# Bank order of the query and key groups, and two reorderings of issue, in a linear attention kernel

### What does this kernel compute?

```python
xn = _layernorm(x, axis=-1)
x = x + _L0_attn_ref(xn, Wq, Wk, Wv, Wo, bo) + _L0_ffn_ref(xn, G1_R, ...)
# attention, 16 heads of 64: phi = elu(.) + 1 of q and k
S = S + pk_t[..., :, None] * v_t[..., None, :]
z = z + pk_t
num = jnp.einsum('bhd,bhde->bhe', pq_t, S)
den = jnp.sum(pq_t * z, axis=-1, keepdims=True) + EPS     # out = (num / den) @ Wo.T + bo
# ffn: linear in xn, two complex 512x512 weights unfolded from small factors
out_real = x_real @ W_real.T - x_imag @ W_imag.T + bias_real
out_imag = x_real @ W_imag.T + x_imag @ W_real.T + bias_imag
```

### What was edited?

Three edits. The four banks of the query and key groups are taken in the order bN0, bN1, bP0, bP1 in place of bP0, bP1, bN0, bN1. In the first chunk of a stage, the fourth set of scores and its mask are issued ahead of the sum of keys. In the other chunks the statistics, and in the last chunk of a stage also the normalization of the next one, are issued ahead of the copy of the state.

```diff
-                qk_banks = [bP[0], bP[1], bN[0], bN[1]]
-                qk_guards = [gP[0], gP[1], gN[0], gN[1]]
+                qk_banks = [bN[0], bN[1], bP[0], bP[1]]
+                qk_guards = [gN[0], gN[1], gP[0], gP[1]]
...
                     emit_scores(c, 2)
                     emit_mask(c, 2)
+                    emit_scores(c, 3)
+                    emit_mask(c, 3)
                     emit_Z(c)
                     emit_Zadds(c)
-                    emit_scores(c, 3)
-                    emit_mask(c, 3)
                     emit_SD(c, 0)
                     emit_SD(c, 1)
                     emit_shadow(c)
...
                     emit_SD(c, 0)
                     emit_SD(c, 1)
+                    mm = c // MC + 1
+                    if mm * MC < NCH_:
+                        if c % MC == 2:
+                            g_stats[mm % 2].before_write("dve")
+                            emit_stats_chunk(mm, 0)
+                            emit_stats_chunk(mm, 1)
+                            emit_stats_chunk(mm, 2)
+                        elif c % MC == 3:
+                            emit_stats_chunk(mm, 3)
+                            emit_rstd(mm)
+                            for cc in range(MC):
+                                emit_normalize(mm, cc)
                     emit_shadow(c)
                     next_num = b + 1
-                mm = c // MC + 1
-                if mm * MC < NCH_:
-                    if c % MC == 2:
-                        g_stats[mm % 2].before_write("dve")
-                        emit_stats_chunk(mm, 0)
-                        emit_stats_chunk(mm, 1)
-                        emit_stats_chunk(mm, 2)
-                    elif c % MC == 3:
-                        emit_stats_chunk(mm, 3)
-                        emit_rstd(mm)
-                        for cc in range(MC):
-                            emit_normalize(mm, cc)
```

### What does the profiler show before the change?

The page is one execution under the profiler, slowest core; times in us unless marked ns, Lnnn a source line. Parts: engine busy times, 40 slices in busy tenths (PEclk is TensorE's granted clock), DMA queues, the critical chain, the costliest instruction groups (busy, mean ns, idle before and its releaser), DMA issues.

```text
span 2287.4 us, 33428 instructions; the slowest of 8 cores (2276.8 to 2287.4 us)
## 1 busy us (share of the span) xinstructions
PE 1792.5 (78%) x11792; PEld 911.0 (40%) x11792; DVE 968.6 (42%) x2148; ACT 550.7 (24%) x885; POOL 19.3 (1%) x35
## 2 busy tenths in 40 slices
PE   2555878788888878787887878888787878888787
PEld 1202444444343444444344444434444443444443
DVE  0055433444443444435343344434444444444333
ACT  2432212232212213222122213212221322222120
POOL 2000000000000000000000000000000000000000
PEclk9999889797987889897888979798888978788898
DMA  8301010101101010101101010110101010110000
GB/s 133 45 1 37 20 56 1 56 19 38 37 23 52 19 42 15 54 21 38 38 19 56 1 56 19 38 37 19 56 19 45 12 45 31 38 37 19 29 1 37
DMA packets 23548, 77.82 MB, mean 34 GB/s; under 512 B 2832, under 2 KB 2848, under 8 KB 23392
## 3 DMA queue, kind: packets, MB, share of 16 engines
q1 hardware_dynamic: 9216, 33.56, 4.7%
q10 hardware_dynamic: 9216, 33.56, 4.0%
q0 software_dynamic: 4960, 8.57, 2.6%
HBM read 50.53 MB, written 33.55 MB: 37 GB/s over the span
## 4 chain that ended last, share of the span: by engine, by line
PE 62%; DVE 24%; ACT 7%; issue 5%; DMA 1%; POOL 0%; DVEq 0%; ACTq 0%; POOLq 0%
PE bP L685 12%; PE bN L744 10%; PE bP L530 10%; PE bP L690 10%; PE bN L530 8%; DVE sc_sb L579 4%; DVE out L714 3%; DVE att_tok L640 3%; ACT pk_tok L776 2%; DVE st L453 2%; DVE st L454 2%; PE bT L494 2%; PE bS L565 2%; DVE xn_fm L503 2%; DVE rec_t L639 1%
## 5 line engine op out<-in xcount | busy, mean ns | idle before, releaser
L744 PE MATMUL bN<-wt_Wv,xn_fm 128*128 128x512 bf16 x1024 | 304.6, 464 | 36.2 <-DVE phi_k L543 36.1
L685 PE MATMUL bP<-wt_Wo,att_fm 128*128 128x512 bf16 x1024 | 281.5, 437 | 21.7 <-DVE att_fm L665 21.7
L690 PE MATMUL bP<-wstg,xn_fm 128*128 128x512 bf16 x1024 | 231.5, 379 | 0.0
L635 DVE TENSOR_SCALAR den_t<-bN 128x4 f32<-128x4 f32 x256 | 41.3, 161 | 422.1 <-PE bN L612 392.2
L579 DVE TENSOR_TENSOR sc_sb<-bS,mask 128x512 bf16<-128x512 f32 x256 | 177.0, 691 | 98.0 <-PE bS L565 90.9
L744 PEld LDWEIGHTS bN<-wt_Wv,xn_fm 128*128 128x128 bf16 x1024 | 117.2, 118 | 205.5 <-issue 140.4
L539 ACT ACTIVATE xn_tok<-bP 128x512 bf16<-128x512 f32 x128 | 76.6, 598 | 482.8 <-PE bP L530 400.6
L685 PEld LDWEIGHTS bP<-wt_Wo,att_fm 128*128 128x128 bf16 x1024 | 110.3, 110 | 180.0 <-issue 98.6
L756 ACT CAST v_sb<-bN 128x512 bf16<-128x512 f32 x128 | 75.1, 587 | 344.5 <-PE bN L744 342.5
L690 PEld LDWEIGHTS bP<-wstg,xn_fm 128*128 128x128 bf16 x1024 | 100.2, 98 | 120.8
L714 DVE TENSOR_TENSOR out<-bP,x 128x512 f32<-128x512 f32 x128 | 88.5, 691 | 140.9 <-PE bP L698 135.5
(11 more groups left out here) (103 smaller groups left out, 1817.1 us busy)
## 6 DMA issues: line engine op xcount, KB each, us to landing
x<-L_attn_x SPq DMA_DIRECT2D x64, 512.0 KB, 4.5
y<-out ACTq DMA_DIRECT2D x64, 512.0 KB, 4.3
wstg<-L_attn_Wq POOLq DMA_DIRECT2D x4, 512.0 KB, 11.5
wstg<-L_attn_Wk POOLq DMA_DIRECT2D x4, 512.0 KB, 21.5
wstg<-L_attn_Wv POOLq DMA_DIRECT2D x4, 512.0 KB, 9.1
wstg<-L_attn_Wo POOLq DMA_DIRECT2D x4, 512.0 KB, 8.9
ident<-c_ident POOLq DMA_DIRECT2D x1, 32.0 KB, 6.7
mask<-c_mask POOLq DMA_DIRECT2D x1, 32.0 KB, 6.7
```

The lines of the kernel that those rows point to most:

```text
L685: K.pe(lambda e, ic=ic, bk=bk: e.matmul(bP[bk][:, :], att_fm[:, ic, :], wt["Wo"][:, ic, 512 * bk:512 * (bk + 1)], start=(ic == 0), stop=Fa ...
L690: K.pe(lambda e, kc=kc, bk=bk, cmb2=cmb2: e.matmul(bP[bk][:, :], xn_fm[:, kc, 128 * cmb2:128 * (cmb2 + 1)], m_sb[:, kc, 512 * bk:512 * (bk ...
L744: K.pe(lambda e, kc=kc, bk=bk, cm=cm: e.matmul(bN[bk][:, :], xn_fm[:, kc, 128 * cm:128 * (cm + 1)], wt["Wv"][:, kc, 512 * bk:512 * (bk + 1 ...
```

### How fast was the old version?

| | before |
|---|---|
| time, median of 3 | 2291.1 us (2290.29 to 2438.77) |
| profiled execution | 2288.98 us, span 2287.4 us |
| PE, matmuls | 1792.5 us, 78% of the span |
| DVE | 968.6 us, 42% |
| ACT | 550.7 us, 24% |
| mean granted TensorE clock, by core | 0.864 to 0.868 |
| chain that ended last | PE 62%, DVE 24%, ACT 7%, issue 5% |

### What was expected?

TensorE was taken to set the pace where the change acts; two waits saved 36 + 11 = 47 us, 2291 - 47 = 2244 us, and a little for the clock gave 2242 us, with 2222 to 2264 us for 8 times in 10.

### Faster or slower?

The kernel now needs 2.2% less time.

The kernel after the change takes 2245.38 us (median of 8 runs, 2239.24 to 2250.82); the ratio to the kernel before is 0.9784, with a 95% interval of 0.9767 to 0.9802, so it is 2.2% faster. The kernel before took 2290.29 to 2298.40 us beside it, so some 49 us were saved. The forecast was 2242 us, 49 us under the 2291 us that it started from. Runs in which the cores of a whole die took over 1% longer with a lower TensorE clock are left out of every ratio here; three runs that are kept, of 2346.76 to 2348.72 us in experiments 4 and 6, show the same on a smaller scale.

A forecast was written before the change was run, and what follows sets the result against it.

The forecast's parts named there:

- the strongest way to end slower: Value matmuls at half clock: three more such stretches in each of 16 stages cost 80 us, giving 2324 us.
- sum of two waits: TensorE's waits at the values, 36 us, and at the first query group, 11 us: 47 us saved.

The follow-up runs named there:

- experiments 4 and 6: 4: bank order alone plus first chunk's values in bP, against the kernel before, ratio 1.0183; 6: bank order alone plus values' wait for phi_k put back, 1.0182.

### Why was the prediction right?

The main cause, shown: the order of the banks takes two waits of TensorE off the path. With that edit alone the kernel took 2236 us, against 2291 to 2299 us before on the same chip; TensorE's idle time fell by 54.4 us, 48.6 us of it in the two waits, while its busy time stayed within 1.6 us. With the other two edits alone the ratio was 1.0004 (0.999 to 1.0018).

TensorE's time in one core of each kernel, each with all 11,792 matmuls in its trace (idle is the span less the busy time; "key wait" is the values' wait for the last key group's phi, "start wait" the first query group's wait for the addition of x):

| kernel | span, us | busy, us | idle, us |
|---|---|---|---|
| before | 2287.4 | 1792.5 | 494.9 |
| the whole change | 2242.3 | 1794.8 | 447.5 |
| bank order alone | 2234.6 | 1794.1 | 440.5 |
| the two reorderings alone | 2297.0 | 1797.7 | 499.3 |
| key wait alone gone, by the new order with the start wait put back | 2252.7 | 1798.8 | 453.9 |
| key wait alone gone, by the first values in bP | 2276.2 | 1817.6 | 458.6 |
| start wait alone gone, the first values in bP | 2331.0 | 1846.8 | 484.2 |
| start wait alone gone, the key wait put back | 2330.1 | 1843.1 | 487.0 |

The idle time falls in every kernel where a wait was taken away, by that wait within some 6 us; the busy time of the same matmuls differs by up to 54 us, and that is the clock.

- The prediction said that the values' wait for the last key group's phi, 36.1 us, goes whole, since the banks bN are now filled two groups earlier. Right: after the change no such wait is left. With this wait alone gone, and the one at the query groups kept, the ratio was 0.984, which is 36.7 us of 2294.89 us. With the same wait taken away by forming the first values in bP only some 18 us were gained, since TensorE's busy time rose by 25.1 us. The Trainium skill, "Perfetto Trace Analysis", section Optimizing Tensor Performance, Matmuls, says that independent groups of matmuls should rotate through different PSUM banks, so that emptying one overlaps the next group. The trace agrees: the key groups already rotated and had no such wait among themselves (0.0 us of idle time before them); the wait lay where the rotation met the next user, who began with the banks filled last.
- It said that the first query group then waits only for the copy of the normalized chunk, 11 us less. The size of the wait was right: 15.1 to 15.5 us were left of 27.5 us. The price was not that of the row. Taken away on top of the values' wait it was worth 21 us (2257.58 to 2236.14 us, first runs of the two kernels), and taken away alone it cost some 40 us (ratio 1.0183, with the values' wait still there).
- It counted 0 for issuing the fourth scores ahead of the sum of keys, since VectorE's masks set the pace. Right, but for a few microseconds: with the two reorderings alone the scores' wait for the sum fell from 12.6 to 6.1 us, and the sum got a wait of 17.5 us for the mask. TensorE's idle time rose by some 4 us, and the time did not measurably change.
- It counted 0 for the earlier normalization, since that waits for VectorE's statistics. Right: ScalarE sat idle for 8.09 us there where it had sat idle for 1.30 us, and TensorE's wait for the normalized chunks stayed at 52.6 us.
- It added 2 us for a clock that less idle time might keep up. No run shows that: TensorE's busy time was nowhere below the 1792.5 us of before in the table above.
- It named the clock as the strongest way to end slower, by value matmuls at half clock for part of their time, 1.7 us for each group of 16. In the kernel as changed this did not come: the time at half clock was 608 us against 617 us. It did come when only the wait at the query groups was taken away: the first chunk's values then took 5.3 us in each of 16 stages in place of 3.6 us, the time at half clock was 2 x (1 - 0.849) x 2328.2 = 703 us, and TensorE's busy time rose by 54.3 us (1792.5 to 1846.8 us), which less the 12.5 us of waiting gives some 42 us lost. The first chunk's values make up about half of that rise (84.8 against 57.8 us); the rest is other matmuls at half clock.

What the prediction could not know is therefore whether the clock stays neutral. Its sum of two waits holds for the change as a whole, where the granted clock is the same, and not for each part: taken away one after the other, the two waits gave 36 us and then 21 us in one order, and in the other 38 us lost and then 97 us gained (2295 to 2333 to 2236 us). That the total came out at the sum of the waits rests on a clock that no row of before promised; so far it was luck.

The Trainium skill, "TensorE: Matmul & The Clock Gate", section A second HAM failure mode: psum-queue depth-cycling, says that frequent short idle times of TensorE between groups of matmuls, in a kernel that cycles through PSUM banks, made the clock go up and down between its two levels (HAM is the page's name for what sets the clock). The trace agrees in part: the clock fell to 0.50 at the values right behind an idle time of 2.2 us, in one arrangement of the waits, and behind the same idle time it stayed at 1.00 in another. Whoever takes from that section that less idle time is always safer has a counterexample here, with 12 us less of it and some 40 us more of time.

Open: why the clock falls behind the same 2.2 us in one kernel and not in the other, and so why the values' wait taken away by the use of other banks cost 25 us of busy time and taken away by the reordered banks only 6 us. Not settled either is whether the bank order alone is better than the whole change by some 9 us (2236 against 2245 us). Only two runs speak for it, but the traces do too: in the cores with all their records TensorE was idle for 440.4 to 443.4 us with the order alone and for 447.5 to 450.0 us with the whole change.

### What carries over to other kernels?

Where several stages share PSUM banks, look at which bank the last groups of one stage fill and which the next stage asks for first; begin each stage with the banks that have been free the longest. A wait that stands on TensorE's path may be summed with others as a first estimate, but once TensorE's clock moves, the parts of a change are not worth what their rows say: time the whole, and look at the mean granted clock and TensorE's busy time beside the waits.

### What did the runs show of the hardware?

Taking away a wait of 0.8 us a stage made the kernel 1.8% slower (1.0183 and 1.0182 in two kernels that do it with different banks; in the second the other wait had grown by 7 us), through the clock: the same matmuls kept TensorE busy for 1846.8 and 1843.1 us in place of 1792.5 us, at a mean granted clock of 0.849 in place of 0.865. Most stages of three kernels took 126.3, 129.7 and 133.1 us, the same again and again within each, and so differed by more than the waits that had been changed; in a fourth they ranged from 126.8 to 131.0 us.
